# Rounding the weights of stage one with fewer VectorE passes: magic numbers from ScalarE, block scales in PSUM, narrower w_down tiles

### What is the reference?

```python
def _quant_elem(x, mbits):              # mbits = 1 for weights, largest value 6
    e = jnp.maximum(jnp.floor(jnp.log2(jnp.maximum(jnp.abs(x), 2.0 ** (-30)))), 0.0)
    step = jnp.exp2(e - mbits)
    return jnp.clip(jnp.round(x / step) * step, -max_norm, max_norm)

def _mx_quant(x, mbits):
    xb = x.reshape(s[:-1] + (s[-1] // BLOCK, BLOCK))
    amax = jnp.max(jnp.abs(xb), axis=-1, keepdims=True)
    scale = jnp.exp2(jnp.floor(jnp.log2(jnp.where(amax > 0, amax, 1.0))) - EMAX)
    return (_quant_elem(xb / scale, mbits) * scale).reshape(s)

x = x + jnp.tanh(g_xattn[0]) * _L0_xattn_ref(ctx, ctx, _layernorm(x))
x = x + jnp.tanh(g_ffn[0]) * _L0_ffn_ref(_layernorm(x), w_gate, w_up, w_down)
x = x + jnp.tanh(g_xattn[1]) * _L1_xattn_ref(_layernorm(x), ctx, ctx, mask, wq, wk, wv, wo)
x = x + jnp.tanh(g_ffn[1]) * _L1_ffn_ref(_layernorm(x), ...)
```

### Which lines change?

The magic number that rounds an element now comes from its square: ScalarE squares the scaled weight into bf16, GpSimd bounds the square by 36, and ScalarE writes slope times square plus base into PSUM. VectorE then makes three passes: maximum with -6 fused with the add, the subtraction, and minimum with 6 fused with the multiplication by the block scale, which GpSimd did before. Block maxima and scales live in PSUM. w_down is cut into four tiles of 1024 columns and two tiles that pair the last 352 columns of two row blocks, so there are 17 tiles and 19 steps instead of 15 and 18. PSUM banks are assigned anew: keys have one bank instead of two, values one, and the normalized x and the attention output share one; the weight transposes have one bank instead of two. The low parts of the V split and of the K heads, and the last five rotation sums, move from VectorE to GpSimd. Weight transposes run one step earlier, and the instruction order within a step differs on all engines.

```diff
                 k_swap, k_t1, k_t2 = r_swap, r_cos, r_sin
                 k_rot = alloc(st, "k_rot", [P, HALF], F32)
                 v_out = alloc(st, "v_out", [P, 512], F32)
-                WQ = INTER
+                WQ = 2 * D
                 w_raw = raw2
                 w_u = alloc(st, "w_u", [P, 2, WQ], F32)
-                w_m = alloc(st, "w_m", [P, WQ], F32)
+                w_y = alloc(st, "w_y", [P, WQ], BF16)
+                w_d = alloc(st, "w_d", [P, WQ], BF16)
                 w_q = alloc(st, "w_q", [P, 2, WQ], BF16)
-                NB = INTER // BLK
-                w_amax = alloc(st, "w_amax", [P, NB], F32)
-                w_s = alloc(st, "w_s", [P, 3, NB], F32)
+                NB = WQ // BLK
                 w_rs = alloc(st, "w_rs", [P, 3, NB], F32)
                 bk = bank(st, "a_bk", [P, 512], F32)
                 bv = bank(st, "a_bv", [P, 512], F32)
-                bt = bank(st, "a_bt", [P, 512], F32)
+                bx = bank(st, "a_bx", [P, 512], F32)
                 bs = bank(st, "a_bs", [P, 512], F32)
-                bo = bank(st, "a_bo", [P, 512], F32)
-                bw = [bank(st, f"a_bw{i}", [P, 1024], BF16) for i in range(2)]
-                bc = bank(st, "a_bc", [P, 512], F32)
-                b_ctx = [bc, bk, bv, bo]
-                b_k = [bk, bc]
...
                     def to_units(t):
                         pool.wait_ge(s_wsc, t + 1)
-                        need(pool, s_wq, t - 1)
+                        need(pool, s_wd, t - 1)
                         pool.tensor_tensor(w_view(w_u[:, t % 2, :], t), w_view(w_raw[:, t % 3, :], t),
                                            scale_view(w_rs[:, t % 3, :], t), ALU.mult).then_inc(s_wu, 1)
                     def split_v_lo(c):
-                        for k in range(C // 2, C):
+                        for k in range(C):
                             pool.wait_ge(s_vhi, C * c + k + 1)
                             pool.tensor_tensor(kv_lo[:, 1, k, :], kv_raw[:, 1, k, :], kv_hi[:, 1, k, :].bitcast(F32),
                                                ALU.subtract).then_inc(s_vlo, 1)
-                    to_units(0)
+                    def k_head_lo(i):
+                        pool.wait_ge(s_khi, C + i + 1)
+                        pool.tensor_tensor(kv_lo[:, 0, :, head_cols(i)], kv_raw[:, 0, :, head_cols(i)],
+                                           kv_hi[:, 0, :, head_cols(i)].bitcast(F32), ALU.subtract).then_inc(s_klo, 1)
+                    def bound_square(t):
+                        pool.wait_ge(s_wy, t + 1)
+                        pool.tensor_scalar(whole(w_y, t), whole(w_y, t), TOP_SQUARE, None, ALU.min).then_inc(s_wb, 1)
                     for t in range(STEPS):
+                        if t < NT:
+                            to_units(t)
                         if t < B:
                             ln_root(pool)
+                        if t < NT:
+                            bound_square(t)
                         if t in (T_IN, T_IN + 1):
                             ln_root(pool, 0)
                         if t == T_IN + 1:
                             input_units(pool, 0)
                             input_back(pool, 0)
-                        w = t - W0
-                        if 0 < w + 1 < NT:
-                            to_units(w + 1)
                         u = t - KV0
                         if t == 1:
...
-                            if u < U_DVE:
-                                need(pool, s_kst, 16 * u)
-                                pool.tensor_tensor(k_rot[:, :], k_t1[:, :], k_t2[:, :], ALU.add).then_inc(s_krot, 1)
+                            need(pool, s_kst, 16 * u)
+                            pool.tensor_tensor(k_rot[:, :], k_t1[:, :], k_t2[:, :], ALU.add).then_inc(s_krot, 1)
                             if u == 7:
                                 split_v_lo(1)
-                        if 0 <= w < NT:
-                            pool.wait_ge(s_wr, w + 1)
-                            pool.tensor_tensor(w_view(w_q[:, w % 2, :], w), w_view(w_q[:, w % 2, :], w),
-                                               scale_view(w_s[:, w % 3, :], w), ALU.mult).then_inc(s_wq, 1)
+                        if u in K_SPLIT_AT:
+                            k_head_lo(K_SPLIT_AT.index(u))
...
+                    def square(t):
+                        act.wait_ge(s_wu, t + 1)
+                        need(act, s_wm, t)
+                        act.activation(whole(w_y, t), whole(w_u[:, t % 2, :], t), ACT.Square).then_inc(s_wy, 1)
+                    def magic(t):
+                        act.wait_ge(s_wb, t + 1)
+                        need(act, s_wd, t)
+                        act.activation(whole(bm, t), whole(w_y, t), ACT.Copy, bias=MAGIC_BASE,
+                                       scale=MAGIC_SLOPE).then_inc(s_wm, 1)
...
                     for t in range(STEPS):
                         if t < 2:
                             for b in range(4 * t, 4 * t + 4):
                                 split_ctx(b)
+                        w = t - W0 - 1
+                        if 0 <= w < NT:
+                            weights_back(w)
+                        if 0 <= t - 1 < B:
+                            b = t - 1
+                            act.wait_ge(s_xT, b + 1)
+                            need(act, s_sim, b)
+                            act.activation(xb_hi[:, :, :], by_chunk(bx[:, :]), ACT.Copy).then_inc(s_xhi, 1)
+                        if t < NT:
+                            square(t)
+                        if 0 <= t - 2 < B:
+                            b = t - 2
+                            act.wait_ge(s_max, b + 1)
+                            act.activation(sim_p[:, :], bs[:, 0:P], ACT.Exp, bias=sm[:, 1:2], scale=L0_SCALE,
+                                           accum_out=sm[:, 2:3]).then_inc(s_exp, 1)
+                        if t < NT:
+                            magic(t)
                         if t < B:
                             need(act, s_xT, t)
                             ln_apply(act, x_res[:, t, :], xn[:, :])
...
-                        r, n = tile_rows(t), blocks_of(t) * BLK
-                        u, m = w_u[0:r, t % 2, 0:n], w_m[0:r, 0:n]
-                        dve.wait_ge(s_wu, t + 1)
-                        need(dve, s_dve, rounded_at[0])
-                        a = mark(dve.tensor_scalar(m.bitcast(I32), u.bitcast(I32), EXP_BITS, None, ALU.bitwise_and))
-                        if t + 2 < NT:
-                            block_max(t + 2)
-                        dve.wait_ge(s_dve, a)
-                        a = mark(dve.tensor_scalar(m, m, 1.0, 1.5 * 2.0 ** 22, ALU.max, ALU.mult))
-                        return a
-                    def weights_add(t, a):
-                        r, n = tile_rows(t), blocks_of(t) * BLK
-                        u, m = w_u[0:r, t % 2, 0:n], w_m[0:r, 0:n]
-                        dve.wait_ge(s_dve, a)
-                        return mark(dve.tensor_tensor(u, u, m, ALU.add))
-                    def weights_sub(t, a):
-                        r, n = tile_rows(t), blocks_of(t) * BLK
-                        u, m = w_u[0:r, t % 2, 0:n], w_m[0:r, 0:n]
-                        dve.wait_ge(s_dve, a)
+                    def weights_add(t):
+                        dve.wait_ge(s_wm, t + 1)
+                        u = whole(w_u[:, t % 2, :], t)
+                        return mark(dve.scalar_tensor_tensor(u, u, -6.0, whole(bm, t), ALU.max, ALU.add))
+                    def weights_sub(t, at):
+                        dve.wait_ge(s_dve, at)
+                        need(dve, s_wq, t)
+                        dve.tensor_tensor(whole(w_d, t), whole(w_u[:, t % 2, :], t), whole(bm, t), ALU.subtract).then_inc(s_wd, 1)
+                    def weights_scaled(t):
+                        dve.wait_ge(s_wd, t + 1)
                         need(dve, s_wT, t - 1)
-                        rounded_at[0] = mark(dve.tensor_tensor(w_q[0:r, t % 2, 0:n], u, m, ALU.subtract))
-                        return rounded_at[0]
-                    def weights_clip(t, a):
-                        r, n = tile_rows(t), blocks_of(t) * BLK
-                        u = w_q[0:r, t % 2, 0:n]
-                        dve.wait_ge(s_dve, a)
-                        dve.tensor_scalar(u, u, 6.0, -6.0, ALU.min, ALU.max).then_inc(s_wr, 1)
-                    rounded_at = [0]
+                        dve.scalar_tensor_tensor(w_view(w_q[:, t % 2, :], t), w_view(w_d, t), 6.0,
+                                                 scale_view(w_s[:, t % 3, :], t), ALU.min, ALU.mult).then_inc(s_wq, 1)
...
-                            if u >= U_DVE:
-                                dve.wait_ge(s_kt1, u + 1)
-                                dve.wait_ge(s_kt2, u + 1)
-                                dve.wait_ge(s_kst, 16 * u)
-                                dve.tensor_tensor(k_rot[:, :], k_t1[:, :], k_t2[:, :], ALU.add).then_inc(s_krot, 1)
```

(199 more changed lines are left out.)

48 lines of the change are left out of this document (10 added, 38 removed).

### What did one profiled run look like?

How to read it: one execution, slowest core, us unless ns; L and a number is a source line. 1 busy time by engine, 2 the same in 40 slices (tenths; PEclk the granted TensorE clock), 3 DMA queues, 4 the chain that set the end, 5 groups by cost and what they waited for, 6 DMA issues and landing times.

```text
span 898.6 us, 12223 instructions
## 1 busy us (share of the span) xinstructions
PE 778.9 (87%) x3816; PEld 594.2 (66%) x3824; DVE 635.5 (71%) x1117; ACT 426.8 (47%) x1068; POOL 374.8 (42%) x313
## 2 busy tenths in 40 slices
PE   2678777665666887899999999999999999999998
PEld 2566655554233456677777778777777777777875
DVE  5999979994689774666666666666666666656655
ACT  2443432224334354655555655655556656555520
POOL 2467757864466563523333333222333332234320
PEclk9798999678899798999999999999999999999999
DMA  8533231212500003310310310401203101000002
GB/s 299 188 117 107 89 109 56 79 47 97 161 1 0 1 1 83 101 41 24 82 49 12 105 35 0 117 23 56 60 23 82 47 12 53 19 1 1 1 1 93
DMA packets 52234, 55.60 MB, mean 62 GB/s; under 512 B 7576, under 2 KB 33304, under 8 KB 52192
## 3 DMA queue, kind: packets, MB, share of 16 engines
q1 hardware_dynamic: 52192, 55.09, 19.6%
HBM read 44.59 MB, written 10.49 MB: 61 GB/s over the span
## 4 chain that ended last, share of the span: by engine, by line
PE 54%; ACT 3%; DVE 2%; POOL 1%; issue 1%; DVEq 0%; ACTq 0%; POOLq 0%
PE c_q L168 6%; PE c_q L166 6%; PE c_q L167 6%; PE c_ot L1488 6%; PE c_o L166 6%; PE c_o L167 6%; PE c_o L168 6%; PE c_s L1475 6%; PE c_pt L1482 3%; ACT pr L1258 1%; POOL wo_lo L1243 1%; DVE nmax L1336 0%; ACT pT L1265 0%; DVE oT_lo L1347 0%; PE c_o L1602 0%
## 5 line engine op out<-in xcount | busy, mean ns | idle before, releaser
L1212 POOL TENSOR_TENSOR pn<-pr,rinv 128x512 f32<-128x512 f32 x64 | 66.7, 1042 | 335.6 <-DVE rinv L1343 335.6
L1258 ACT ACTIVATE pr<-sc_m,nmax 128x128 f32<-128x128 f32 x256 | 99.7, 391 | 111.8 <-DVE nmax L1338 111.8
L166 PE MATMUL c_o<-wo_hi,oT_hi 128*128 128x512 f32 x256 | 107.8, 421 | 3.3 <-DVE oT_lo L1347 3.3
L167 PE MATMUL c_o<-wo_lo,oT_hi 128*128 128x512 f32 x256 | 101.9, 398 | 0.0
L168 PE MATMUL c_o<-wo_hi,oT_lo 128*128 128x512 f32 x256 | 101.9, 398 | 0.0
L166 PE MATMUL c_q<-xT_hi,split 128*128 128x512 f32 x240 | 99.6, 415 | 0.0
L168 PE MATMUL c_q<-xT_hi,split 128*128 128x512 f32 x240 | 94.7, 395 | 0.0
L167 PE MATMUL c_q<-xT_lo,split 128*128 128x512 f32 x240 | 94.1, 392 | 0.0
L1475 PEld LDWEIGHTS c_s<-raw 128*128 128x128 f32 x512 | 67.4, 193 | 31.4 <-issue 31.3
L144 POOL TENSOR_TENSOR r_sin<-r_swap,tab 128x512 f32<-128x512 f32 x64 | 82.4, 1287 | 9.3 <-ACT r_swap L139 8.6
L149 DVE TENSOR_TENSOR r_cos<-c_q,tab 128x512 f32<-128x512 f32 x60 | 41.5, 692 | 63.1 <-ACT r_swap L139 63.1
(11 more groups left out here) (258 smaller groups left out, 1939.5 us busy)
## 6 DMA issues: line engine op xcount, KB each, us to landing
raw<-in_L_xattn_wq_dram SPq DMA_DIRECT2D x32, 256.0 KB, 4.8
wo_raw<-in_L_xattn_wo_dram SPq DMA_DIRECT2D x28, 256.0 KB, 2.6
kt_scratch<-k_rot SPq DMA_DIRECT2D x16, 256.0 KB, 2.0
v_scratch<-v_out SPq DMA_DIRECT2D x16, 256.0 KB, 2.3
raw<-kt_scratch SPq DMA_DIRECT2D x8, 512.0 KB, 3.7
raw<-v_scratch SPq DMA_DIRECT2D x8, 512.0 KB, 5.1
raw<-in_L_ffn_w_down_dram SPq DMA_DIRECT2D x8, 344.0 KB, 3.9
raw<-in_L_ffn_w_gate_dram SPq DMA_DIRECT2D x10, 256.0 KB, 4.4
```

Source lines behind the costliest of these rows:

```text
L166: pe.matmul(out_ap, lhs[0], rhs[0], start=start, stop=False)
L167: pe.matmul(out_ap, lhs[0], rhs[1], start=False, stop=False)
L1212: pool.tensor_tensor(pn[:, :, :], pr[:, :, :], rinv[:, :].unsqueeze(2).broadcast_to([P, R, S]), ALU.mult).then_inc(s_nrm, 1)
L1258: last = act.activation(pr[:, h, :], sc_m[:, h, :], ACT.Exp, bias=nmax[:, 1, h:h + 1], scale=L1_SCALE, accum_out=rsum[:, h:h + 1])
```

### How long did it take before?

| | before |
|---|---|
| median of 3 runs | 897.91 us |
| lowest, highest | 897.91, 901.89 us |
| span of the profiled execution | 898.6 us |
| PE busy | 778.9 us (87%) |
| DVE busy | 635.5 us (71%) |
| ACT busy | 426.8 us (47%) |
| POOL busy | 374.8 us (42%) |

### What was expected?

VectorE was taken to bound stage one, busy 193 of the first 220 us; about 1 us from each of eight early steps, 2 from each of eight later and 2 from the start, 26 us, gave 872 us, range 851 to 892.

### What happened to the run time?

Run time went up by 1.2%.

The changed kernel takes 910.55 us (median of 4 runs, 909.39 to 912.34) beside 898.58 us for the kernel before on the same chip: 1.0116 times the time of before, 95% interval 1.009 to 1.0143. It is slower, by 12 us. The profiled execution spans 907.6 us, against 898.6.

A forecast was written before the change was run, and what follows sets the result against it.

The forecast's parts named there:

- VectorE bounds stage one, and relieving it frees up to 47 us: Stage one: VectorE is busy 193 of the first 220 us; at most 47 us could go, leaving about 170 us.
- A new ring between GpSimd and ScalarE: Each stage-one step: operations passing between GpSimd and ScalarE in turn make 9.6 us, with normalization and hops 11 to 12.
- The bound costs GpSimd about 1.1 us: Stage one, each step: GpSimd's pass limiting the squared weights was put at about 1.1 us.
- A step takes 12.1 us now: Stage one of the kernel before: a step takes about 12.1 us, from 218 us for 18 steps.
- eight late steps gain 2 us each: Later part of stage one: each of eight steps was expected to become 2 us shorter.
- 2 us gained at the start, 8 in the early steps, 16 in the late ones: Stage one: 2 us from the start, about 1 from each of eight early steps, 2 from each of eight later: 26.
- It ends slower: Stage one: bound over 2 us and single banks lining engines up give 13.5 us a step, about 915 us; chance 0.11.

### Why was the prediction wrong?

The forecast was 872 us, range 851 to 892; it came out at 910.55, beside 898.58 for the kernel before. These were its steps:

- *VectorE bounds stage one, and relieving it frees up to 47 us.* The saving was real and larger: VectorE's busy total fell by 58 us (635.5 to 577.7), and the three new passes took 1.2 us each, 3.6 together, where 4.1 had been estimated. But VectorE was then idle for over 100 of the first 240 us, so its work was no longer what set the time.
- *A new ring between GpSimd and ScalarE will set the step, with 9.6 us of operations and 11 to 12 us in all.* Right, and seen in the trace link by link: units 1.92, square 1.06, bound 2.77, magic 1.03, swap 1.2, sine product 1.28, rotation sum 1.28, with hops 10.83 us in a late step. In the early steps, with the first attention's work between, it came to 13.0 us on average, beyond the count.
- *The bound costs GpSimd about 1.1 us.* This is the term that failed. It took 2.77 us for 1024 bf16 columns, longer than the two-input f32 product over the same columns (1.92 us). No row of before had such a pass, and the estimate rested on none. The Trainium skill, page "GPSIMD Engine Reference", section 4.1, calls one-input elementwise work on GpSimd "roughly line-rate"; the trace does not agree, as VectorE did the same pass in 0.43 us. What the error was worth can be estimated: leaving out all 2.77 us took 44 us off the kernel, so in proportion the 1.7 us that the forecast lacked are worth about 27 us. With a bound of 1.1 us the kernel would then have taken about 884 us, inside the range.
- *A step takes 12.1 us now, and eight late steps gain 2 us each.* This failed too. The 12.1 us were the whole of stage one divided by its steps, the start included. From the 9th to the 16th key unit the kernel before took 10.2 us a step, so an expected step of about 10 us was hardly a gain there. The changed kernel took 9.7. The first four of these seven steps gained 4.9 us together, and the last three lost 1.4 us; there the changed kernel still rounds its two added tiles, while the one before had done with rounding two key units earlier. The forecast had no term for the added tiles and the nineteenth step.
- *2 us gained at the start, 8 in the early steps, 16 in the late ones.* Measured: 9.3 us lost, 2.3 lost, 3.5 gained, so each part missed by 10 to 13 us, and 2.3 us more were lost behind the last key unit, where the forecast had nothing. No reason was given for the start's 2 us. In the new order ScalarE's split of K and V waits behind tile 1's square, bound and magic, and GpSimd's V split and step 2 wait for that. Putting the splits ahead, nothing else, brought the first key unit forward by 3.7 us and the kernel to 907.05 us, beside 900.95 for the kernel before. With the bound left out the start was only 0.9 us late.
- *It ends slower if the bound takes over 2 us and single key and value banks line the engines up: 13.5 us a step for 19 steps, about 915 us.* The bound's part came true; its chance of 0.11 was too low. The banks' part did not show: with two key banks the seven late steps took 68.7 us instead of 68.0, and the kernel 915.49 us. A single value bank was not tried; the trace shows no TensorE wait for it in the changed kernel between 40 and 220 us. That 915 was near the result is luck: 19 steps of 13.5 us are 256 us, 38 more than the 218 of before, and would have given about 936.

The main cause of the slower kernel is this serial exchange between GpSimd and ScalarE: ScalarE's magic pass waits for GpSimd's 2.77 us bound, and the key swap that GpSimd needs next is issued behind the magic pass. Two runs show it from both sides. With the bound left out the kernel took 866.07 us, and a late step 7.97 us instead of 10.83. With all work kept and only the magic pass moved, behind the normalization and the swap, it took 870.30 us, 0.9672 of before, with late steps of 8.43 us. So the savings on VectorE were real, and the place of one waiting instruction on ScalarE hid them.

TensorE's lower clock does not explain the loss. Its granted clock was 0.87 in the early steps against 0.93 before, but TensorE was done with the key product 3.3 us before the swap that reads it in an early step, and 3.4 us in a late one.

What of the start's 9.3 us belongs to which link, beyond the 3.7 us above, was not taken apart further. One candidate is in the trace: GpSimd now takes all four parts of the first V split, 5.2 us, where it took two in 3.0 us before. The 2.3 us at the end of the stage, which all variants share, were not tried in a run either. The trace shows GpSimd's quantization of the next stage's first input ending at 213.2 us before, ahead of the last key unit. Its place follows the number of weight tiles, so with two more it now ends at 231.5 us, behind that unit, and TensorE's next instruction starts at 231.8 us.

### What carries over to other kernels?

When work moves off the fullest engine in a chain of small passes through other engines, add up the cycle that comes back to the same engine within one step, each engine's program order included, and compare that sum with the step. A pass that must wait for another engine should not stand ahead of one whose input is already there: moving the waiting magic pass behind two ready swap copies, and with them behind the normalization, was worth 40 us here, nearly as much as leaving the 2.77 us pass out altogether (44 us). Compare a step with steps of the same stretch, not with the average over the stage. Price a pass on an engine only from a row of that engine and kind; where there is none, let the range cover more than twice the estimate (here it was 2.5 times).

### What did the runs show of the hardware?

- A one-input minimum on GpSimd over 128 x 1024 bf16 took 2.77 us, a two-input f32 product 1.92 us, and VectorE did the same minimum in 0.43 us.
- Small scale passes on VectorE were steady with the 32 scales a row in PSUM and not in SBUF. In PSUM one of them took 0.18 to 0.20 us each time in the changed kernel. In SBUF, with the two key banks, it took between 0.17 and 1.89 us, 0.58 on average, the multiplication by the scale 1.44 instead of 1.21 us, and one of GpSimd's units passes 3.96 instead of 1.92 us. The pass of 1.89 us ended at 137.46 us, within 0.1 us of that units pass (137.43). The Trainium skill, page "SBUF — State Buffer", section "Who interferes with whom", says that some VectorE operations on SBUF and GpSimd lock each other out for a whole instruction; the numbers agree. In the changed kernel, with few such operations, GpSimd's sine product averaged 1.28 us instead of 1.61, which fits, but was not tried by itself.
